# A modulated attention and local-attention network on one core: the feed-forward part computed transposed, P transposed by VectorE and moved by DMAs, the Newton step on GpSimd

## The diff under test

P is transposed on VectorE in 32x32 blocks (`p_turn`) and DMAs move the blocks to `pw`, in the layout in which TensorE reads them (`p_move`); TensorE's transposes of P and ScalarE's copies of them go. V is gathered in 4 or 5 transfers a tile where it was 8 or 10. In the feed-forward part a DMA shifts the tokens (`ffn_shift`), ScalarE sums, squares and normalises them, and TensorE transposes them and computes the hidden units with the units on the partitions (`ffn_up`), so that the bias is a value per partition: GELU reads PSUM with it on ScalarE, VectorE adds the other bias and multiplies while it reads PSUM (`ffn_gated`), and the transposes of the product go. Centring of W1, its store and the bias rows of the setup are replaced by a scaling and a transposed bias. The guard and the Newton step for the rotary norms go from VectorE to ScalarE and GpSimd. The pipeline takes one frame more (the feed-forward part of q-3), and the steps of all queues are put in a new order; the frames' lists are left out here.

```diff
-AHEAD = 2
+AHEAD = 4
 LOADED = 3
-WO_LOADS = 64
+WO_LOADS = 16
 MASKED = -1.0e25
 EPS = 1e-5
 RMS_SCALE = float(D) ** -0.5
-POOL_SETUP = 5
+POOL_SETUP = 11
 LN_SCALE = 65536.0
...
+            def p_move(q, s):
+
+                sp.wait_ge(pv_done, q * 2 + (s + CR))
+                sp.sem_inc(pw_free, 1)
+                sp.wait_ge(tr_done, q * 2 + (s + 1 + CR))
+                for w in range(WINS):
+                    for half in range(2):
+                        low = w // 2 * BAND + half * WIN
+                        sp.dma_start(pw[low:low + WIN, w % 2], pT[w * WIN:(w + 1) * WIN, half]).then_inc(pw_in, 16)
+
+            def ffn_shift(q):
+
+                sp.wait_ge(x_upd, q * 2 + (2 + CR))
+                sp.dma_start(xy[1:P, :, 1, :], xy[0:P - 1, :, 2, :]).then_inc(f_sh, 16)
+                sp.dma_start(xy[0:1, 1, 1, :], xy[P - 1:P, 0, 2, :]).then_inc(f_sh, 16)
+
...
+            def newton(q, s):
+                tile = q * 2 + s
+                pool.wait_ge(guard_done, tile + (1 + CR))
+                nc.gpsimd.tensor_tensor(n2g[:], n2r[:], tiny[:, 0:1].to_broadcast([P, KQ * HPC]), ALU.add).then_inc(ng_done, 1)
+                pool.wait_ge(y0_done, tile + (1 + CR))
+                nc.gpsimd.tensor_tensor(nt[:], z0[:], z0[:], ALU.mult).then_inc(na_done, 1)
+                pool.wait_ge(na_done, tile + (1 + CR))
+                pool.wait_ge(ng_done, tile + (1 + CR))
+                nc.gpsimd.tensor_tensor(nt[:], nt[:], n2g[:], ALU.mult).then_inc(nb_done, 1)
+                pool.wait_ge(nb_done, tile + (1 + CR))
+                nc.gpsimd.tensor_tensor(nt[:], three_halves[:, 0:1].to_broadcast([P, KQ * HPC]), nt[:], ALU.subtract).then_inc(nc_done, 1)
+                pool.wait_ge(nc_done, tile + (1 + CR))
+                pool.wait_ge(rot_done, tile * 2 + CR)
+                nc.gpsimd.tensor_tensor(rn[:], nt[:], z0[:], ALU.mult).then_inc(rn_done, 1)
+
...
+            def ffn_mean(q):
+                pool.wait_ge(f_su, q + (1 + CR))
+                pool.wait_ge(f_ss, q + CR)
+                nc.gpsimd.tensor_tensor(nmf[:], suf[:], neg_inv[:, 0:1].to_broadcast([P, TPB]), ALU.mult).then_inc(f_nm, 1)
+
+            def ffn_scales(q):
+
                 pool.wait_ge(f_ss, q + (1 + CR))
-                nc.gpsimd.tensor_tensor(vaf[:], ssf[:], eps[:, 0:TPB], ALU.add).then_inc(f_var, 1)
+                nc.gpsimd.tensor_tensor(vaf[:], ssf[:], eps_sum[:], ALU.add).then_inc(f_var, 1)
                 pool.wait_ge(f_var, q + (1 + CR))
-                pool.wait_ge(f_hgb, q * 2 + CR)
-                pool.wait_ge(f_hab, q * 2 + CR)
+                pool.wait_ge(f_yn, q + CR)
                 nc.gpsimd.tensor_tensor(rsf[:], vaf[:], neg_half[:, 0:TPB], ALU.pow).then_inc(f_rstd, 1)
+                pool.wait_ge(f_rstd, q + (1 + CR))
+                nc.gpsimd.tensor_tensor(nrf[:], nmf[:], rsf[:], ALU.mult).then_inc(f_nr, 1)
 
...
-            def ffn_gated(q, s):
-                pool.wait_ge(f_gelu, q + (1 + CR))
-                pool.wait_ge(f_hab, q * 2 + (s + 1 + CR))
-                pool.wait_ge(f_hT, q * 2 + (s - 1 + CR))
-                nc.gpsimd.tensor_tensor(hm[:, s], ha[:, s], gg[:, s], ALU.mult).then_inc(f_hm, 1)
+                nc.gpsimd.tensor_tensor(xb[:].rearrange("p t (a d) -> p t a d", a=2), xf, b2all[:, at_tile(layer_of(q)), :].rearrange("p l (a d) -> p l a d", a=2).to_broadcast([P, TPB, 2, D // 2]), ALU.add).then_inc(f_xb, 1)
 
...
+            def guard(q, s):
+
+                act.wait_ge(red_done, (q * 2 + s) * 2 + (2 + CR))
+                act.wait_ge(rn_done, q * 2 + (s + CR))
+                nc.scalar.activation(n2r[:], n2[:], ACT.Relu, bias=minus_tiny[:]).then_inc(guard_done, 1)
+
...
-            def pt_copy(q, s):
-                act.wait_ge(pturn_done, q * 2 + (s + 1 + CR))
-                act.wait_ge(pv_done, q * 2 + (s + CR))
-                nc.scalar.activation(pT[:].rearrange("p (b c) t -> p b (c t)", b=2), po[:], ACT.Copy).then_inc(pt_copied, 1)
-
             def o_copy(q, s):
                 act.wait_ge(pv_done, q * 2 + (s + 1 + CR))
                 act.wait_ge(wo_done, q * 2 + (s + CR))
-                nc.scalar.activation(oT[:].rearrange("p (b c) t -> p b (c t)", b=2), po[:], ACT.Copy).then_inc(o_copied, 1)
+                nc.scalar.activation(oT[:].rearrange("p c (m j) -> p m c j", j=BAND), po[:].rearrange("p m (c j) -> p m c j", j=BAND), ACT.Copy).then_inc(o_copied, 1)
 
...
             def ffn_y_copy(q):
                 act.wait_ge(f_xT, q + (1 + CR))
-                act.wait_ge(f_hg, q * 2 + CR)
-                act.wait_ge(f_ha, q * 2 + CR)
-                act.wait_ge(f_yc, q + CR)
-                nc.scalar.activation(yTf[0:64, 0:S], Z[0:64, 0:S], ACT.Copy)
-                nc.scalar.activation(yTf[64:P, 1:S + 1], Z[64:P, 0:S], ACT.Copy).then_inc(f_yT, 1)
+                act.wait_ge(f_gw, q + CR)
+                nc.scalar.activation(ynT[:], Z[:, 0:S], ACT.Copy).then_inc(f_yT, 1)
+
+            def ffn_sums(q):
+                act.wait_ge(f_sh, q * 32 + (32 + CR))
+                act.wait_ge(f_nm, q + CR)
+                for i in range(TPB):
+                    last = nc.scalar.activation(sqf[:, i, :], yf[:, i, :], ACT.Copy, accum_out=suf[:, i:i + 1])
+                last.then_inc(f_su, 1)
 
             def ffn_squares(q):
-                act.wait_ge(f_yc, q + (1 + CR))
+                act.wait_ge(f_nm, q + (1 + CR))
                 act.wait_ge(f_var, q + CR)
                 for i in range(TPB):
-                    last = nc.scalar.activation(sqf[:, i, :], Z[:, i * P:(i + 1) * P], ACT.Square, scale=RMS_SCALE, accum_out=ssf[:, i:i + 1])
+                    last = nc.scalar.activation(sqf[:, i, :], yf[:, i, :], ACT.Square, bias=nmf[:, i:i + 1], accum_out=ssf[:, i:i + 1])
                 last.then_inc(f_ss, 1)
 
-            def ffn_gelu(q):
-                act.wait_ge(f_hgb, q * 2 + (2 + CR))
-                act.wait_ge(f_hm, q * 2 + CR)
-                nc.scalar.activation(gg[:], hg[:], ACT.Gelu).then_inc(f_gelu, 1)
+            def ffn_normalise(q):
+                act.wait_ge(f_nr, q + (1 + CR))
+                act.wait_ge(f_xT, q + CR)
+                for i in range(TPB):
+                    last = nc.scalar.activation(yn[:, i, :], yf[:, i, :], ACT.Identity, scale=rsf[:, i:i + 1], bias=nrf[:, i:i + 1])
+                last.then_inc(f_yn, 1)
+
+            def ffn_gelu(q, L):
+                act.wait_ge(f_gv, q + (1 + CR))
+                act.wait_ge(f_m2, q + CR)
+                for c, (_, size) in enumerate(FCH):
+                    if c == 2:
+                        act.wait_ge(f_gw, q + (1 + CR))
+                    src = PO[0][:, c * S:(c + 1) * S] if c < 2 else T[0:size, 0:S]
+                    last = nc.scalar.activation(ggT[0:size, c, :], src, ACT.Gelu, bias=b1T[0:size, at_tile(L), 3 + c:4 + c].rearrange("p l c -> p (l c)"))
+                last.then_inc(f_gelu, 1)
                 nc.scalar.preload_act_table_set("natural_log_exp_and_others")
 
-            def ffn_h_copy(q, s):
-                act.wait_ge(f_hT, q * 2 + (s + 1 + CR))
-                act.wait_ge(f_z, q * 2 + (s - 1 + CR))
-                nc.scalar.activation(hT[:, s, :], T[:, 0:3 * P], ACT.Copy).then_inc(f_hTc, 1)
-
...
-            def guard(q, s):
-                dve.wait_ge(red_done, (q * 2 + s) * 2 + (2 + CR))
-                nc.vector.tensor_scalar(n2g[:], n2[:], 1e-24, None, ALU.max).then_inc(guard_done, 1)
-
-            def newton(q, s):
-                tile = q * 2 + s
-                dve.wait_ge(y0_done, tile + (1 + CR))
-                nc.vector.scalar_tensor_tensor(out=nt[:], in0=y0[:], scalar=-0.5, in1=y0[:], op0=ALU.mult, op1=ALU.mult).then_inc(na_done, 1)
-                dve.wait_ge(na_done, tile + (1 + CR))
-                nc.vector.tensor_tensor(nt[:], nt[:], n2g[:], ALU.mult).then_inc(nb_done, 1)
-                dve.wait_ge(nb_done, tile + (1 + CR))
-                dve.wait_ge(rot_done, tile * 2 + CR)
-                nc.vector.scalar_tensor_tensor(out=rn[:], in0=nt[:], scalar=1.5, in1=y0[:], op0=ALU.add, op1=ALU.mult).then_inc(rn_done, 1)
 
...
+            def p_turn(q, s):
+                dve.wait_ge(norm_done, q * 2 + (s + 1 + CR))
+                dve.wait_ge(pw_in, (q * 2 + s) * MOVES + CR)
+                nc.vector.transpose(pT[:].rearrange("p k (h j) -> p h k j", j=WIN), pr[:, s].rearrange("p c (a k j) -> p (c a) k j", a=2, j=WIN)).then_inc(tr_done, 1)
+
...
-            def ffn_gate(q, s):
-                if s == 0:
-                    dve.wait_ge(f_rstd, q + (1 + CR))
-                    dve.wait_ge(f_gelu, q + CR)
-                dve.wait_ge(f_hg, q * 2 + (s + 1 + CR))
-                nc.vector.scalar_tensor_tensor(out=hg[:, s], in0=G[0][:, 0:F], scalar=rsf[:, s:s + 1], in1=bias1[:, F:2 * F],
-                                               op0=ALU.mult, op1=ALU.add).then_inc(f_hgb, 1)
-
-            def ffn_value(q, s):
-                dve.wait_ge(f_hm, q * 2 + (s - 1 + CR))
-                if s == 0:
```

(143 more changed lines are left out.)

743 lines of the change are left out of this document (315 added, 428 removed).

## The program it belongs to

```python
x = attn_x                                       # 16 batches x 256 tokens x 128, float32
# 1: layer norm, modulation, causal attention with one head, gated residual (not touched)
h = layernorm(x) * (1 + cb) + sb
y = h
for i in range(6):                               # DEPTH; 16 heads of 64, windows of 32 tokens
    t = shift_tokens(y)                          # features 64:128 come from the token before
    q, k, v = split(t @ Wqkv[i], 3)              # 128 -> 3 x 1024
    q = rotary(l2norm(q) * q_scale[i]); k = rotary(l2norm(k) * k_scale[i])
    P = softmax(mask(q @ k.T * 8))               # each window sees itself and the window before
    y = (P @ v) @ Wo[i] + y                      # 1024 -> 128
    t = shift_tokens(y)
    n = (t - mean(t)) / sqrt(var(t) + 1e-5) * g[i] + b[i]
    a, gate = split(n @ W1[i] + b1[i], 2)        # 128 -> 2 x 341
    y = (a * gelu(gate)) @ W2[i] + b2[i] + y     # 341 -> 128
out = x + gb * y
```

## Where the time went without the edit

| | |
|---|---|
| median of 3 runs | 3366.18 us (3363.25 to 3371.04) |
| the profiled execution: time, span | 3367.3 us, 3365.5 us |
| TensorE matmuls, busy | 3244.6 us, 96% (64,406 instructions) |
| TensorE weight loads, busy | 2382.4 us, 71% |
| VectorE, busy | 2574.7 us, 77% |
| GpSimd, busy | 2484.7 us, 74% |
| ScalarE, busy | 2387.6 us, 71% |
| DMA, mean | 66 GB/s, 24.6% of 16 engines |
| mean granted clock of TensorE | 0.984 |

### Its profile

One profiled execution on the slowest core, in us unless ns is written; L12 is line 12 of the kernel. 1 busy time (PEld: TensorE's weight loads), 2 busy tenths in 40 slices (PEclk: granted clock), 3 DMA queues, 4 the chain that ended last, 5 costly groups with the idle time before them and its releaser, 6 DMA issues. The chain is left out here.

```text
span 3365.5 us, 161808 instructions
## 1 busy us (share of the span) xinstructions
PE 3244.6 (96%) x64406; PEld 2382.4 (71%) x64406; DVE 2574.7 (77%) x3610; ACT 2387.6 (71%) x4352; POOL 2484.7 (74%) x2081
## 2 busy tenths in 40 slices
PE   5589999999999999999999999999999999999996
PEld 4247777777777777777777777777777777777775
DVE  5268787787878778787787878778787877878784
ACT  2257777777777777777777777777777777777774
POOL 2567777777777777777777777777777777777773
PEclk8789999999999999999999999999999999999998
DMA  5022222232222232222222222222222222222221
GB/s 143 27 64 64 62 62 58 59 91 61 65 62 59 58 84 68 62 65 60 59 76 76 60 62 65 58 78 74 59 63 62 62 70 82 58 59 64 63 60 50
DMA packets 156366, 221.85 MB, mean 66 GB/s; under 512 B 31099, under 2 KB 56841, under 8 KB 156325
## 3 DMA queue, kind: packets, MB, share of 16 engines
q1 hardware_dynamic: 156324, 221.31, 24.6%
HBM read 28.20 MB, written 4.24 MB: 10 GB/s over the span
## 5 line engine op out<-in xcount | busy, mean ns | idle before, releaser
L487 POOL TENSOR_TENSOR rsum<-rsum,rn 128x1024 f32<-128x1024 f32 x384 | 726.7, 1903 | 415.5 <-DVE rn L948 415.4
L479 POOL TENSOR_TENSOR rsum<-prod 128x512 f32<-128x512 f32 x768 | 971.8, 1276 | 40.1 <-DVE prod L925 28.3
L925 DVE TENSOR_TENSOR prod<-gp,tables 128x1024 f32<-128x1024 f32 x768 | 920.0, 1218 | 58.1 <-ACT sq L655 44.5
L1207 PE MATMUL gp<-wqkv,yT 128*128 128x512 f32 x1536 | 800.2, 603 | 1.5 <-DVE prod L925 0.9
L655 ACT ACTIVATE sq<-gp 128x512 f32<-128x512 f32 x768 | 459.6, 598 | 171.0 <-PE gp L1207 146.4
L493 POOL TENSOR_TENSOR pr<-pr,pinv 128x1024 f32<-128x1024 f32 x192 | 365.2, 1902 | 211.4 <-DVE pinv L971 211.4
L663 ACT ACTIVATE qT<-tp 128x512 f32<-128x512 f32 x384 | 229.3, 597 | 394.3 <-PE tp L1217 394.0
L1217 PEld LDWEIGHTS tp<-ident,rsum 128*128 128x128 f32 x3072 | 368.6, 142 | 163.0 <-ACT qT L663 63.6
L932 DVE TENSOR_REDUCE n<-sq 128x16 f32<-128x1024 f32 x384 | 457.2, 1211 | 23.6 <-ACT sq L655 23.6
L1217 PE MATMUL tp<-ident,rsum 128*128 128x128 f32 x3072 | 468.9, 276 | 5.4 <-POOL rsum L487 4.0
L1262 PEld LDWEIGHTS zp<-wo,oT 128*128 128x128 f32 x3072 | 375.3, 193 | 92.4 <-issue 91.7
(11 more groups left out here) (234 smaller groups left out, 4826.6 us busy)
## 6 DMA issues: line engine op xcount, KB each, us to landing
vw<-v SPq DMA_DIRECT2D x1152, 128.0 KB, 2.3
vw<-v SPq DMA_DIRECT2D x576, 64.0 KB, 2.0
wqkv<-in_L_ffn_Wqkv SPq DMA_DIRECT2D x24, 256.0 KB, 3.6
wqkv<-in_L_ffn_Wqkv SPq DMA_DIRECT2D x6, 512.0 KB, 4.4
wo<-in_L_ffn_Wo SPq DMA_DIRECT2D x24, 128.0 KB, 2.9
x<-in_L_attn_x SPq DMA_DIRECT2D x4, 512.0 KB, 8.0
out<-x SPq DMA_DIRECT2D x4, 512.0 KB, 4.5
vw<-in_L_ffn_W SPq DMA_DIRECT2D x1, 2046.0 KB
```

The costliest lines, as they stand in the source:

```text
L479: nc.gpsimd.tensor_tensor(rsum[:, c].rearrange("p (h x d) -> p h x d", x=2, d=DH // 2), straight, crossed[:, :, ::-1, :], ALU.add).then_in ...
L487: nc.gpsimd.tensor_tensor(both, both, rn[:, 2 * i * HPC:(2 * i + 2) * HPC, None].to_broadcast([P, 2 * HPC, DH]), ALU.mult).then_inc(rot_do ...
L925: nc.vector.tensor_tensor(prod[:, c % 2].rearrange("p (w h d) -> p w h d", w=2, d=DH), G[c % 2][:, None, :].to_broadcast([P, 2, CH]).rearr ...
L1207: last = mm(G[c % 2], yT[:, s, 0:P], wqkv[:, CHUNK_COL[c]:CHUNK_COL[c] + CH], start=True, stop=True)
```

## Measured

The edit hardly moved the run time (-0.46%).

The kernel after the change takes 3351.8 us (median of 5 runs, 3348.95 to 3354.32), the kernel before 3367.14 us in the same runs: a ratio of 0.9954, 95% interval 0.9939 to 0.9968. It is faster by half a per cent, and 3140 us had been forecast, with 3290 us as the upper bound.

What follows compares the result with a forecast made beforehand. TensorE was taken as the bound, busy for all 1000 us of the steady stretch. Net 2.67 us a frame, 256 us in all, gave 3366 - 256 = 3110 us; 30 us of new waits made 3140 us, range 3060 to 3290.

Steps and rivals of the forecast that it cites:

- What TensorE was to lose: TensorE, per frame: P's transposes 1.76 us, centring 0.52, gated values' transposes 0.76, less 0.37 for the up-projection; net 2.67 us.
- The clock: TensorE's granted clock, 1.00 in the steady part, should stay, since TensorE remains over 90% busy.
- the costs on the other engines: VectorE unchanged at 25.6 us a frame, GpSimd at 24.8 with some ten small operations more; all stay below 29.8 us.
- P's transfers: DMAs carrying P to its product on TensorE, said to land 2.0 us after issue.
- the rival way to a slower kernel: TensorE stands for P's landings and transposes, 2 x 5.2 us: frame 7.7 us longer, about 4100 us; slower given 0.10.
- I add 0.3 us of new waits a frame: Waits in the in-order queues, whose slack is only 4 us: 0.3 us a frame, 30 us in all.
- The filling of the pipeline: At the start, filling one stage more costs part of a frame, and the shorter setup returns about as much.

## Looking back

### Why the prediction was wrong

**What TensorE was to lose: right.** The forecast took away the transposes of P, the centring and the transposes of the gated values, 3.04 us a frame, and added 0.37 us for the up-projection, 2.67 net. The trace after the change shows 3.00 gone and 0.28 more, 2.73 net. The frame of the kernel before, put at some 32.5 us by counting instructions, is 32.66 us.

**The clock, the costs on the other engines, P's transfers: right in the main.** The granted clock stayed at 1.00 in the steady stretch, with TensorE 97% busy. The transposes of P took VectorE 1.24 us each (1.2 estimated), and VectorE's busy share stayed the same; GpSimd's rose by 1.0 us a frame, which its slack held. TensorE never waited for P: ahead of P times V it was idle for 1.3 us in the whole run. So the rival way to a slower kernel, a stand of TensorE for the transfers of P, did not come about. That these transfers would make the scores slower, by 0.33 us a frame, was in no term of the forecast.

**The step that failed: "I add 0.3 us of new waits a frame".** The frame is 32.44 us where the forecast comes to 30.3 (32.66 - 2.37). In place of 0.3 us, 2.5 us came back on TensorE: 0.33 as slower scores, 2.2 as waits and as pieces that take longer because they start alone. The forecast compared sums of busy time with the frame, 25.6 us on VectorE against 29.8, and took this slack of 4 us as enough for all waits but 0.3 us. But queues that run in order pass a batch from engine to engine and back within one frame. Each such loop, followed from one piece of work to the same piece one frame later, has a length of its own, however idle its engines are, and the frame can't be shorter.

**The main cause of the measured outcome** is that the changed kernel has several loops nearly as long as the old frame of 32.66 us, so that TensorE now stands or goes slowly where it worked before. The longest sets the frame, and three more lie 0.6 us under it:

- Through the shift, 32.3 us: TensorE 17.9 us, VectorE's maxima, gating and update 4.0, the DMA that shifts the tokens 5.6 from the update to its landing, ScalarE's sums and square 1.2, VectorE's products 3.5. Before, no DMA was needed for the shift, since two ScalarE copies wrote the tokens one column further.
- Through ScalarE's list, 31.7 us: TensorE 27.5 us and 4.1 us of ScalarE without a gap ahead of the scores. It is 32.4 us long when the sums of the shifted tokens, 0.67 us, stand in that list.
- Through VectorE, 31.7 us: TensorE 17.8 us and VectorE 13.9 us, nearly without a gap. The change put the gating (1.3 us) and a transpose of P (1.2 us) into that stretch.
- Through one PSUM bank, 31.7 us: TensorE 27.5 us, a square, a norm and a product 3.0 us, a projection 1.1.

That the shift's loop holds the frame at 32.4 us is shown from two sides. With the shift's transfers left out of the computation the frame fell to 31.73 us and the kernel took 3282.8 us. With a copy of 0.9 us put into this loop, while the lists of ScalarE and VectorE had been shortened elsewhere, the frame grew to 33.38 us and the kernel took 3444.9 us, slower than the kernel before. So the shift accounts for 0.7 of the 2.1 us by which the frame missed its forecast (0.1 of the 0.7 is that the scores were faster without these transfers), and the other 1.4 us lie in the loops of 31.7 us. The slower scores are a part of TensorE's share in each loop: with P's transfers left out they took their old time and the frame was 0.35 us shorter, the kernel 3315.8 us.

For ScalarE's list, too, the runs show the effect. With the sums alone moved out of the shift's loop, they fell into this list, the second loop grew to 32.4 us, and the kernel took 3349.7 us, no gain. With two more moves in ScalarE's list, which shortened that loop, it took 3289.4 us, 62 us less than the changed kernel. The loops through VectorE and through the PSUM bank are only read from the chains: with VectorE's transpose also moved out of its stretch the time stayed at 3290.7 us, and the chain of that run was the one through the bank, of the same length. The length of 31.7 us through VectorE was read in the run without the shift's transfers; the 3289.4 us met what was forecast from it, but another loop of the same length would have given that time as well.

**The filling of the pipeline: mis-sized, by some 8 us.** A deeper pipeline was said to cost part of a frame and the shorter setup to return about as much. The first feed-forward part came one frame (32.4 us) later behind the start of the network. Of this the last ten frames returned 15 us, what they gained beyond ten steady ones, and the end of the kernel 2.0 us. The shorter setup returned 6.4 us.

In numbers, a steady frame is 0.22 us shorter, 21 us over 96 frames, where the forecast had 2.37 us and 227 us. These 206 us are nearly all of the distance from 3140 to 3352 us.

What stays open: whether the frame can reach the 29.9 us that TensorE's own pieces would need (32.66 - 2.73). The best kernels here that compute everything have 31.7 us (3289.4 and 3290.7 us); no run had all four loops shortened. How much each half of the change, attention or feed-forward, would give alone was not tried.

### What to carry to other kernels

Where several engines work in order on a software pipeline, a gain on the busiest engine is worth at most the distance to the next loop: follow the chain of waits from one piece of work to the same piece one frame later, add up its links, and do that for each place where the busiest engine would newly stand, before you price the gain by busy time. A step that waits for a DMA must not stand ahead of work that others need. Moving it takes its wait out of one loop and its work into another: here the move alone gave 2 us, since 0.67 us of sums made the next loop as long as the first. Once the other lists were shortened, the same step in its old place cost 154 us. Add up the second loop with the moved step in it before you price the move.

### What the runs showed of the hardware

The shift of the tokens is small, 63.5 KB, and lands late. The timeline of SyncE in the kernel after the change, start and duration of the issues in us, the two transfers of the shift first, then three of V of 256 KB each:

```profile
2028.56 0.76 SPq L340 DMA_DIRECT2D xy<-xy  x1
2029.36 2.79 SPq L341 DMA_DIRECT2D xy<-xy  x1
2033.17 1.82 SPq L322 DMA_DIRECT2D vw<-v  x3
```

The issue of the second transfer, of 0.2 KB, took 2.79 us where one of V takes 0.6, and the tokens were usable 4.82 us after it began. With P's transfers left out, and nothing issued for 7 us ahead of the shift, it was 4.83 us. A transfer of V with four times the bytes lands 4.0 us after its issue. The Trainium skill ("DMA: Bandwidth & Descriptors", section "Why a DMA increments its semaphore by 16 and not by 1") says that a DMA uses the largest number of engines, up to 16, that divides the size of its slowest dimension on both sides, and that 127 partitions therefore run on one. The shift moves 127 partitions, and the trace agrees: its 254 packets of 256 bytes follow one another from 2030.0 to 2033.7 us, at no time more than two of them under way. The DMA share and GB/s of that stretch, and of one in which transfers of P move, are the last two figures of these lines; 0.08 of 16 engines is 1.3 (the other columns are those of the steady stretch above):

```profile
2030.00:2033.70 3.70, 3.70 (x137) 3.03 (x136) 3.64 (x5) 1.09 (x2) 3.38 (x3) 1.00 0.08 18
2037.00:2041.00 4.00, 3.68 (x84) 1.76 (x84) 1.90 (x2) 3.54 (x9) 2.63 (x7) 1.00 0.65 155
```

What the shift would take if it were split over more engines was not tried.

The scores, 128 small matmuls a tile, went along with the DMA traffic: 2.78 us a frame at 66 GB/s, 3.11 us at 97 GB/s, and 2.79 us at 68 GB/s with P's transfers left out. In one frame after the change the rows have 1.73 us for the tile whose scores start at 2007.95, in the middle of eight issues for P (2003.9 to 2009.5 us), and 1.54 us for the one that starts at 2022.83, just ahead of the next eight (2022.95); before the change both took 1.46 us. P times V and the output and down-projections took the same time in both kernels. The total traffic is not the whole of it: with the shift's transfers alone left out they took 2.99 us a frame at 98 GB/s. The runs don't tell by which way the transfers act on them.
